# A decoder layer on one core: other units of work for both attentions, joint loads, and a program without a loop

## What was changed

Nearly every function is rewritten; what is computed stays. The parts:

- A unit (`u` = 0, 1) is now eight heads of all four batches. The index of a head is 8u + 2i + j, with i in 0 to 3 and j in 0 and 1. The number of fills stays at six per group for self attention's maxima, six for its exponentials, and eight and eight for the context.
- The key and query stacks are one tile, `qk_stack`, and the scratch copies one tensor, `qk_scr`. A load brings rows of both: three DMAs per unit where there were six. Each store is one DMA per group, or three for the context, where it was two or six.
- The lower keys are copied by DVE into a tile `k_low` of 64 columns whose first 64 rows hold a causal mask. The lower matmuls contract all rows, and the selecting matmuls are gone.
- Lower values: two heads share a block, head j = 0 on the lower 64 partitions and j = 1 on the upper (`v_low`, written by two ACT copies in place of the DMA). The lower half has one matmul of 128 rows for two heads.
- The mask's rows are written once behind the key rows in `ck_scr`; one load of 51 rows brings both. The shift rows follow.
- x, x1 and x2 have three slots each and stay in SBUF, so the second read of x and the trip of x1 are gone. x2 gets y added in place.
- The four-batch projections of keys and queries are four matmuls of 128 columns each in place of one of 512 (not for the context's keys).
- The context's values are spread by ACT in place of DVE, and one of the two token mixes goes from DVE to POOL, in two passes. The norm is four POOL operations of 128 columns with two scalars each in place of two passes of 512.
- Setup is spread over the first steps: only the weights of self queries and keys are awaited first.
- `step(s)` of every engine lists the calls in another order, up to seven stages deep, and all 23 steps are straight code: no loop, no computed address. The functions `bank`, `max_bank` and `exp_bank` place the waits for PSUM tiles.

The core of the diff:

```diff
-        def schedule(eng, step):
-            for s in range(LAST_STAGE + 1):
-                step(s)
-            with eng.Fori(LAST_STAGE + 1, NQ) as s:
-                step(s)
-            for s in range(NQ, NQ + LAST_STAGE):
+            for s in range(NQ + 7):
                 step(s)
...
+            def bank(key, *released):
+                n = turn_of[0] % 2
+                turn_of[0] += 1
+                if free[n]:
+                    for s, value in free[n]:
+                        pe.wait_ge(s, value)
+                free[n] = released
+                bank_of[key] = proj[n]
+                return proj[n]
...
+            def max_lower(q, u):
+                pe.wait_ge(k_low_ready[u], q + 1)
+                max_bank((q, u, 2))
+                for i in range(I):
+                    for b in range(QB):
+                        for j in range(J):
+                            c = HALF * (QB * i + b)
+                            last = nc.tensor.matmul(score_max[HALF * j:HALF * j + HALF, c:c + HALF],
+                                                    qk_stack[0:ROW1, u, 0, j, i, b, 0:HALF],
+                                                    k_low[0:ROW1, u, j, i, b, :], start=True, stop=True)
+                last.then_inc(max_made, 1)
...
+            def attend_lower(q, u):
...
+                for b in range(QB):
+                    for i in range(I):
+                        c = HALF * (I * b + i)
+                        last = nc.tensor.matmul(sums[32 * i:32 * i + 32, b, 0:HALF], v_low[:, b, u, i, :],
+                                                probs[:, 2, c:c + HALF], start=True, stop=True,
+                                                tile_position=(0, 32 * i))
...
+            def load_self(q, u):
+                if q:
+                    sp.wait_ge(exp_made, max(exp_no[q - 1, u, m] for m in range(3)))
...
+                for (c, n, first_q), (_, _, first_k) in zip(RUNS_Q, RUNS_K):
+                    src = bass.AP(tensor=flat.tensor, offset=flat.offset + first_q * DH * row + u * UT,
+                                  ap=[[row, DH * n], [(3 + first_k - first_q) * DH * row, 2], [1, UT]])
+                    r = ROW0 + DH * c
+                    sp.dma_start(qk_stack[r:r + DH * n, u].rearrange("r t j i b s -> r t (j i b s)"), src)\
+                        .then_inc(self_in[u], 16)
...
+            def load_cross(scr, dst, rows, stored, landed, q, u):
+                if q:
+                    sp.wait_ge(exp_made, max(exp_no[q - 1, u, "c", b] for b in range(QB)))
...
+                for j in range(J):
+                    sp.dma_start(dst[HALF * j:HALF * j + rows, u].rearrange("r i b s -> r (i b s)"),
+                                 scr[q][:, u, j].rearrange("r i s -> r (i s)")).then_inc(landed[u], 16)
+
+            def load_ck(q, u):
+                load_cross(ck_scr, ck_stack, ROWS_BIAS, ck_stored, ck_in, q, u)
...
+            def copy_k_low(q, u):
...
+                nc.vector.tensor_copy(k_low[ROW0:ROW1, u].rearrange("r j i b t -> r (j i b) t"),
+                                      qk_stack[ROW0:ROW1, u, 1].rearrange("r j i b t -> r (j i b) t")[:, :, 0:HALF])\
+                    .then_inc(k_low_ready[u], 1)
...
+            def spread_v_low(q):
...
+                for j in range(J):
+                    nc.scalar.activation(v_low[HALF * j:HALF * j + HALF].rearrange("p b u i c -> p (b u i) c")
+                                         [:, :, DH * j:DH * j + DH], src[:, :, j, DH * j:DH * j + DH], ACT.Copy)\
+                        .then_inc(v_low_ready, 1)
```

More of the change, by code:

```diff
@@ L16 @@
 H, DH = 16, 8
-G = H // 2
+U, I, J = 2, 4, 2
 QB = 4
-PB = QB // 2
 NQ = BATCH // QB
```

2318 lines of the change are left out of this document (1106 added, 1212 removed).

## The program it belongs to

```python
x = x + window_attention(layernorm(x)) @ Wo           # causal, a window of 64 keys
x = x + cross_attention(layernorm(x), ctx, mask)      # 77 keys, mask * -100 added to the scores
x = x + sigmoid(xr @ W_r) * (relu(xk @ W_k) ** 2 @ W_v)   # on h = layernorm(x)
# xr = mu_r * h + (1 - mu_r) * h_prev, xk likewise with mu_k; h_prev is h one token earlier
```

## Where the time went without the edit

| | |
|---|---|
| time, median of three runs | 1031.86 us (1029.51 to 1042.29) |
| the profiled execution | 1036.1 us (its span, first to last instruction) |
| PE busy, PEld busy | 782.1 us (75%), 564.4 us (54%) |
| DVE, ACT, POOL busy | 459.1, 417.5, 380.3 us |
| mean granted clock of TensorE | 0.823 of 2.4 GHz |
| DMA | 110.64 MB in 141,689 packets |
| chain that ended last | PE 50%, SyncE's queue 16%, issue 12%, DMA 12%, DVE, POOL and ACT 3% each |

### Profiler output for the unedited kernel

One profiled execution on the slowest core, in us unless ns is written; L12 is line 12 of the kernel. 1 busy time (PEld: TensorE's weight loads), 2 busy tenths in 40 slices (PEclk: granted clock), 3 DMA queues, 4 the chain that ended last, 5 costly groups with the idle time before them and its releaser, 6 DMA issues.

```text
span 1036.1 us, 35064 instructions
## 1 busy us (share of the span) xinstructions
PE 782.1 (75%) x13999; PEld 564.4 (54%) x14063; DVE 459.1 (44%) x811; ACT 417.5 (40%) x618; POOL 380.3 (37%) x680
## 2 busy tenths in 40 slices
PE   1146866798888778796969696877979787888773
PEld 1025644565566555565747474556656565665542
DVE  1632423444355545344646454353545454344331
ACT  1112322444354536253635363353535454355330
POOL 3630422134352525232535352252533243245133
PEclk9999966887788989687979897686978797898665
DMA  1143357757555655636666665455564646433300
GB/s 41 47 66 84 78 123 113 159 95 153 100 122 122 147 102 128 135 87 133 127 133 134 138 126 134 95 119 100 108 131 101 138 98 146 91 99 85 101 22 10
DMA packets 141689, 110.64 MB, mean 107 GB/s; under 512 B 46803, under 2 KB 127014, under 8 KB 138470
## 3 DMA queue, kind: packets, MB, share of 16 engines
q1 hardware_dynamic: 141542, 108.37, 49.3%
HBM read 61.71 MB, written 41.36 MB: 99 GB/s over the span
## 4 chain that ended last, share of the span: by engine, by line
PE 50%; SPq 16%; issue 12%; DMA 12%; DVE 3%; POOL 3%; ACT 3%; POOLq 0%; DVEq 0%; ACTq 0%
DMA q_stack<-max_mid 7%; PE sums L1347 6%; SPq L378 5%; SPq L417 4%; PE sums L1236 4%; PE proj L1278 4%; PE score_max L1185 4%; SPq L361 3%; PE score_exp L1214 3%; PE score_exp L1225 3%; PE score_exp L1331 3%; PE proj L1152 2%; PE sums L1249 2%; DMA q_scr<-q_parts 2%; PE proj L1300 2%
## 5 line engine op out<-in xcount | busy, mean ns | idle before, releaser
L960 DVE TENSOR_REDUCE cneg_max<-score_max 128x8 f32<-128x616 f32 x128 | 102.2, 799 | 189.6 <-PE score_max L1316 189.5
L716 ACT ACTIVATE cprobs<-score_exp 77x1024 f32<-77x1024 f32 x128 | 130.0, 1016 | 75.5 <-PE score_exp L1331 74.3
L709 ACT ACTIVATE probs<-score_exp 128x1024 f32<-128x1024 f32 x96 | 98.0, 1021 | 140.1 <-PE score_exp L1214 119.5
L1347 PE MATMUL sums<-cprobs,cv_heads 77*32 77x128 f32 x2048 | 100.6, 324 | 35.4 <-issue 33.9
L948 DVE TENSOR_REDUCE neg_max<-score_max 128x8 f32<-128x1024 f32 x64 | 78.5, 1226 | 93.9 <-PE score_max L1185 93.9
L570 POOL TENSOR_TENSOR k_act<-k_relu 128x512 f32<-128x512 f32 x16 | 16.6, 1039 | 203.6 <-ACT k_relu L738 203.6
L1347 PEld LDWEIGHTS sums<-cprobs,cv_heads 77*32 77x32 f32 x2048 | 57.3, 125 | 57.4 <-issue 47.1
L1214 PE MATMUL score_exp<-q_stack,k_stack 114*128 114x64 bf16 x1024 | 50.2, 211 | 49.5 <-DMA q_stack<-max_mid 49.5
L1331 PE MATMUL score_exp<-cq_stack,ck_stack 53*77 53x128 bf16 x1024 | 59.6, 238 | 31.6 <-issue 21.0
L546 POOL TENSOR_TENSOR k_parts<-k_rest,k_parts 128x512 bf16<-128x512 f32 x16 | 18.4, 1153 | 157.7 <-ACT k_parts L636 157.7
L1185 PE MATMUL score_max<-k_stack,q_stack 112*64 112x128 bf16 x1024 | 54.6, 269 | 27.8 <-DMA q_stack<-q_scr 25.8
(11 more groups left out here) (155 smaller groups left out, 1553.1 us busy)
## 6 DMA issues: line engine op xcount, KB each, us to landing
cq_stack<-cq_scr SPq DMA_DIRECT2D x64, 192.0 KB
ck_stack<-ck_scr SPq DMA_DIRECT2D x64, 115.5 KB
k_scr<-k_parts SPq DMA_DIRECT2D x32, 192.0 KB, 3.0
q_scr<-q_parts SPq DMA_DIRECT2D x32, 192.0 KB, 2.3
k_stack<-k_scr SPq DMA_DIRECT2D x32, 192.0 KB
q_stack<-q_scr SPq DMA_DIRECT2D x32, 192.0 KB
cq_scr<-cq_parts SPq DMA_DIRECT2D x32, 192.0 KB, 2.9
x_in<-in_x_dram SPq DMA_DIRECT2D x16, 256.0 KB, 3.4
```

The source lines that it names most:

```text
L709: nc.scalar.activation(probs[:, k, :], score_exp[:, :], ACT.Exp).then_inc(exp_done, 1)
L716: nc.scalar.activation(cprobs[0:TC, n % CSLOTS, :], score_exp[0:TC, :], ACT.Exp).then_inc(cexp_done, 1)
L960: nc.vector.tensor_reduce(cneg_max[p][:, :, :, a, b], score_max[:, :].rearrange("p (j c) -> p j c", j=2)[:, :, 0:4 * TC] .rearrange("p j ( ...
L1347: last = nc.tensor.matmul(sums[1][32 * i:32 * i + 32, b, a, :], cv_heads[0:TC, a, PB * p + b, g, :], cprobs[0:TC, n % CSLOTS, c:c + T], st ...
```

## Timing with the edit

Faster: a run takes 13.3% less time than it did.

The changed kernel takes 893.62 us in the median (882.54 to 901.98), the kernel before 1030.68 us beside it: a ratio of 0.8665, 95% interval [0.8599, 0.8731]. The forecast was 805 us with a range of 715 to 905: faster, as said, but 89 us slower than the number. It is the price of the rival with the late context keys, 893; the mechanism is that rival's, and the agreement of the number is partly chance, as will be seen.

A forecast was written before the change was run, and what follows sets the result against it. TensorE was the bound: work 34.8, shift 0.5, fetch and small waits 4.5, clock 4.0 make a 43.8 us step. 13 + 15 + 1009.7 x 0.772 = 808, less 0.4%: 805 us, range 715 to 905.

The forecast's parts named there:

- the rival with the late context keys: Second unit's context keys land later than 6 us after issue, up to 5 us per step: 893 us; chance 0.17.
- Work: TensorE's full-clock work per step: 38.0 us less 2.0 for selecting matmuls and 1.2 for lower values, 34.8.
- lower values: TensorE's lower-value matmuls go from 64 to 32 as two heads share a block: 1.2 us less per step.
- The branch: TensorE's jump at the loop's end disappears in straight code: 3.3 us less per step.
- The shift: TensorE's wait for four small transfers before the shifted scores: 0.5 us of 2.9 kept per step.
- Fetch and small waits, clock: TensorE per step: 4.5 us for instruction fetch and small waits kept whole; clock loss 4.0 of 8.0 us (bounds 0 and 8).
- the cover: Time from issue of the second unit's context-key load to TensorE's first use of it: some 6 us.
- the prediction's own sign of a wrong sum: TensorE's issue idle over 4 us per step, or ACT, DVE or the context-key load ending its longest waits.
- The end: Drain after the last transposed x: 196.3 us scaled by 0.772, plus 15 us (0 to 40) for one more step.
- Stalls: Rival: neither fetch nor clock costs TensorE anything, 3.5 us of small waits stay: step 38.3, 707 us; chance 0.18.
- The fetch: Rival: TensorE's instruction fetch becomes the bound, four stalls of 3.36 us per step: step 61.9, 1126 us; chance 0.06.
- the 4 us that I had named as a sign: TensorE's idle "issue" time above 4 us per step would show the sum to be wrong.

The follow-up runs named there:

- 52 rows: Changed kernel with one more row of ones in the context-key scratch, so the joint load has 52 rows, not 51: 840.26 us; repeated, 840.15 us.
- 53 rows: Changed kernel with two more rows of ones in the context-key scratch, so the joint load has 53 rows: 1096.59 us, 1.0754 of the kernel before.

## Looking back

### Why the prediction was right, and where its number failed

**Work.** 38.0 - 3.2 = 34.8 us was forecast for a step; by one and the same measure it went from 38.7 to 35.5, 3.2 less. The whole span has 570 us, within the 560 to 580 named. But work is not time: eight selecting matmuls put back cost nothing that can be told, sixteen cost 33 us. Of the 2.0 us that I booked for them, the time shows 0.7 at the most. Their measured work, 2.1, leaves about 1 us for the lower values, where 1.2 was forecast; no run put those matmuls back.

**The branch.** Right: 3.1 us of idle time against 3.3; the clock that I expected behind it did not come back.

**The shift.** Right in kind: 0.5 us in the whole span, where I had kept 0.5 in each step. Only the trace shows it; no run undid the new order by itself.

**Fetch and small waits, clock.** With the keys in time, the steps of the two runs with 52 rows have 4.9 to 5.3 us of idle time and 2.6 to 3.3 of clock, where I had 0.5 + 4.5 and 4.0. Their steps, 44.4 and 43.4, stand on both sides of the 43.8 forecast, but with about 1 us more work than its 34.8 and about 1 us less lost to the clock. In the changed kernel itself both terms are larger by what the keys cost.

**The load of the context's keys: the term that was mis-sized.** The prediction held "by the page the load is slower but within the cover, and the sum would be some tenths of a microsecond per step higher", and kept late keys as a rival with a chance of 0.17. The packets show 5.30 us in the median (6.4 for the second unit) where 52 rows take 1.29. With some 1 us from the issue to the first packet, and up to 2.5 from the last packet until TensorE goes on, the keys were usable 8.0 to 11.2 us after their issue in all but one of the 14 waits; the cover was 3.4 to 5.5 us where I had counted some 6. That the load of the keys ends TensorE's longest waits was the prediction's own sign of a wrong sum, and it came. Taking the slowness away (52 rows) gains 3.1 and 4.1 us of a step: 2.2 and 2.6 idle, 1.2 and 1.9 clock. Over nine steps that is 28 to 37 us; the loop exceeded my 394 by 34.

The lanes, 4, 16, 13 and 1 to 2 for 51, 48, 52 and 53 rows, are what the Trainium skill, "DMA: Bandwidth & Descriptors", section "Why a DMA increments its semaphore by 16 and not by 1", has: the largest number of engines up to 16 that divides the slowest dimension, 3, 16, 13 and 1. The trace agrees: with 53 rows packets of 99 ns start 95 ns apart, so that neighbours overlap a little, and with overlaps under 20 ns left out the medians are 3, 16, 13 and 1. It names no engine. What failed was the estimate drawn from the Trainium skill's bandwidth, 1.5 us. It counted one transfer of 126 KB, and a load is two in the same lanes; for both the same figure gives an estimated 2.9 us. The load took 3.45 us at the least, 102 packets of mostly 99 ns in three lanes, and up to 9.01: in the one followed above, a packet takes 99 ns at first and some 500 from 420.0 us on, while the load of `qk_stack` issued at 416.98 runs beside it. The rule spoke against this change, and I weighed it with a price from the Trainium skill and not with the 3.0 to 8.1 us of landings that the trace had the earlier trace rows.

**The end: the other term that failed.** I scaled fill, loop and end by one ratio, 0.772, and added 15 us. Start and fill came as forecast (12.1 for 13, 240 for 235). The end did not scale: 200.6 us against 151 + 15, and it is 200 to 207 in every variant of the changed kernel but the one with 53 rows, whatever was done to keys, norm or clock. Measured as a step is, the end of before is 115.1 us of work, 33.7 of clock and 47.6 idle; now it is 118.3, 34.7 and 47.6, so none of the three shrank. The order has one step more behind the last transposed x, and so the work of the fill fell by far more than a step's 8%, from 176.2 to 137.0 us, and that of the end rose. That the fill alone met its number is therefore partly luck: fill and end together went from 500.6 to 440.7 us, a ratio of 0.88.

About half of what the end loses is lost in the last 60 us, which are alike in both kernels: 25 us idle in each, 15 lost to the clock before and 18 now. First before, then the changed kernel:

```profile
980.00:1010.00 30.00, 22.73 (x267) 15.69 (x266) 8.19 (x17) 11.77 (x15) 7.89 (x14) 0.61 0.07 19
1010.00:1037.00 27.00, 9.67 (x34) 7.20 (x34) 3.91 (x9) 2.39 (x4) 7.89 (x14) 0.56 0.04 10
```

```profile
820.00:850.00 30.00, 22.80 (x251) 16.77 (x252) 6.50 (x12) 10.88 (x14) 11.79 (x16) 0.50 0.04 11
850.00:880.00 30.00, 12.67 (x52) 10.58 (x51) 4.46 (x10) 2.76 (x5) 13.23 (x17) 0.50 0.06 17
```

The last links show why a shorter step does not shorten this part (timeline of the changed kernel):

```profile
855.35 2.07 PE L528 MATMUL proj<-wT,cattT 128*128 128x128 f32 x8 [0.75 <-ACT cattT L1123]
857.56 0.69 DVE L1508 TENSOR_TENSOR x<-proj,x 128x512 f32<-128x512 f32 x1 [4.13 <-PE proj L528]
858.28 0.87 DVE L1387 BATCH_NORM_STATS2 stats<-x 128x6 f32<-128x128 f32 x4
...
860.72 1.04 POOL L923 TENSOR_TENSOR root<-var,neg_half 128x4 f32<-128x4 f32 x1
861.94 3.14 POOL L931 TENSOR_SCALAR xn<-x,mean,root 128x128 f32<-128x128 f32 x4 [0.18 <-POOL root L923]
865.13 1.12 PE L302 MATMUL proj<-ident,xn 128*128 128x128 f32 x4 [7.71 <-POOL xn L931]
```

One engine works at a time; TensorE stands 7.71 us for a norm. That such links set the last 60 us is argued from the trace; no run took one of them out with an effect (the norm in two passes shortens one by 1.1 us, and the end by 0.9). The 140 us ahead of them hold 101 us of TensorE's work.

**The sum.** 880.4 of span in the profiled execution against 808 (the median execution is 11 us longer, and no trace shows where): start -1, fill +5, loop +34, end +34. About half of the miss is the rival that I had named, the other half the scaling of the end; that the rival's 893 was met exactly is chance, since its 5 us per step were 3.1 to 4.1 and the end made up the rest. With 52 rows the kernel stands at 840, and the 35 us to 805 are as many as the end is too long.

**The other rivals.** Stalls did not vanish. The fetch is not the bound: idle time without a waiter in the nine steps is 26 us in the changed kernel, 2.9 a step, below the 4 us that I had named as a sign; with 52 rows it is 33 to 38, 3.7 to 4.2 a step, at that mark. POOL was forecast at about 24 us a step and has 27.8, because the norm's four pieces take 3.2 us; it costs nothing that two runs can tell. DVE and ACT, put at 28.4 and 27.6 where the terms named add up to 28.1 and 27.2, have 26.8 and 27.0.

### What to carry to other kernels

Before joining transfers, count the rows that the joint one has: whether it runs in 16 lanes or in three decides more than the issue that is saved, and a padding row can be the cheapest cure. When a load is priced, count all transfers that share its lanes. Scale only what repeats: a deeper order moves work from the fill to the end, and the last links of a pipeline take as long as before. Work taken off a busy engine that also stalls is worth less than its time, because the stalls and the clock absorb it; put it back in a run to learn its price.

### What the runs showed of the hardware that was not expected

In both kernels and in every variant but the one with 53 rows, every gap of TensorE without a waiter that is longer than 1.7 us, 187 in all, ended 1.2 to 1.9 us behind the end of a packet of 16 KB on the instruction queue (the first 50 us left out). Such packets come once in some 8 us, so by chance one gap in twelve would. With 53 rows 8 gaps do, and the other 15 are the waits for keys told above. Two of them in the first run with 52 rows, first the timeline (start, us, instruction, idle before), then the packets (start to end, us) from the list:

```profile
451.82 1.01 PE L412 MATMUL score_exp<-qk_stack,k_low 114*64 114x64 bf16 x29 [5.93 <-issue]
...
513.24 0.26 PE L448 MATMUL sums<-probs,v_low 128*32 128x64 f32 x1 [5.44 <-issue]
```

```
q8 instruction 16384 bytes: 449.09 to 450.33
q8 instruction 16384 bytes: 510.76 to 511.88
```

TensorE had stopped at 445.9 and 507.8, some 3 us before either packet began. So these gaps are the fetch, as the prediction took them to be. The nine gaps behind the branch in the kernel before, 3.0 to 3.5 us each, are among them: what the branch cost was a fetch too. More data traffic did not lengthen the gaps (57 us in 15, where the two runs with 52 rows have 62 in 17 and 52 in 16), and 15% more fetched packets did not either (53 us in 19). What decides when a packet is asked for stays open.
